# Pass 5 of a graph network: twelve destination tiles instead of ten summed from weighted blocks

## The edit

Two more destination tiles of pass 5 are weighted, and two fewer are sparse. The constants that follow from the list change with it.

```diff
-WEIGHTED = {0: DENSE[1:16:2], 5: DENSE[1::2]}
+WEIGHTED = {0: DENSE[1:16:2], 5: sorted(DENSE[1::2] + DENSE[4:16:8])}
```

## The program it belongs to

```python
def _L3_gnn_ref(x, edge_row, edge_col, edge_val, weight, learnable_diag, bias):
    gathered = edge_val[:, None] * x[edge_col]
    e1 = jax.ops.segment_sum(gathered, edge_row, num_segments=N_NODES)
    e2 = e1 * (learnable_diag + 1.0)
    e4 = x - e2
    return e4 @ weight + bias
...
x = _layernorm(x + _L3_gnn_ref(x, src, dst, edge_weight, ...), axis=-1)
```

## Where the time went without the edit

| what | value |
|---|---|
| median of 3 runs | 6144.3 us (6137.87 to 6165.89) |
| the profiled execution's own time | 6154.02 us |
| its span | 6152.4 us |
| PE (TensorE) busy | 5039.2 us, 82% |
| POOL (GpSimd) busy | 3744.4 us, 61% |
| DVE (VectorE) busy | 3758.3 us, 61% |
| ACT (ScalarE) busy | 1678.2 us, 27% |
| chain that ended last, by engine | PE 37%, POOL 20%, DVE 13%, issue 13%, DMA 10% |

### Its profile

The page is one execution under the profiler, slowest core; times in us unless marked ns, Lnnn a source line. Parts: engine busy times, 40 slices in busy tenths (PEclk is TensorE's granted clock), DMA queues, the critical chain, the costliest instruction groups (busy, mean ns, idle before and its releaser), DMA issues.

```text
span 6152.4 us, 104768 instructions
## 1 busy us (share of the span) xinstructions
PE 5039.2 (82%) x36004; PEld 4187.6 (68%) x36004; DVE 3758.3 (61%) x13502; ACT 1678.2 (27%) x4718; POOL 3744.4 (61%) x3737
## 2 busy tenths in 40 slices
PE   5878886699997999878888799950599986788887
PEld 3767675478775888757777688840588863577665
DVE  5676777377875899658787322242477756454543
ACT  3777776111111111112222100000233322233332
POOL 6766767677776777766666677743200023777776
PEclk8999998799998999989999899975799987899998
DMA  5443434677778888976666777751799962333333
GB/s 152 130 129 122 132 123 135 206 224 225 223 222 264 273 272 270 289 234 201 195 199 210 241 221 220 220 158 49 239 307 319 323 215 79 112 112 112 112 113 97
DMA packets 702174, 1180.93 MB, mean 192 GB/s; under 512 B 131306, under 2 KB 510312, under 8 KB 698924
## 3 DMA queue, kind: packets, MB, share of 16 engines
q0 software_dynamic: 212192, 625.22, 34.9%
q1 hardware_dynamic: 489450, 548.94, 27.4%
HBM read 1010.58 MB, written 164.46 MB: 191 GB/s over the span
## 4 chain that ended last, share of the span: by engine, by line
PE 37%; POOL 20%; DVE 13%; issue 13%; DMA 10%; ACT 5%; SPq 2%; DVEq 0%; ACTq 0%; POOLq 0%
POOL ring L2245 13%; PE PS L2340 12%; PE PS L2316 6%; POOL more L2245 5%; PE PS L2458 3%; PE PS L2319 3%; DMA ring<-expert_inputs 3%; PE PS L2402 2%; PE PS L2546 2%; PE PS L2555 2%; DMA pick<-dense_blocks 2%; PE PS L2362 2%; POOL expert_inputs L2260 2%; PE PS L2443 1%; ACT HH L2733 1%
## 5 line engine op out<-in xcount | busy, mean ns | idle before, releaser
L2245 POOL DMA_INDIRECT ring<-planes,REC x1566 | 1563.1, 998 | 650.0 <-issue 495.9
L2340 PE MATMUL PS<-HH,pick 128*128 128x256 bf16 (+1 forms) x7836 | 988.8, 276 | 82.5 <-DMA pick<-dense_blocks 47.4
L2340 PEld LDWEIGHTS PS<-HH,pick 128*128 128x128 bf16 x7836 | 767.3, 99 | 208.0 <-DMA pick<-dense_blocks 54.8
L2245 POOL DMA_INDIRECT ring<-in_x,REC x555 | 597.3, 1076 | 271.8 <-issue 147.2
L2319 PE MATMUL PS<-ring,pick 128*128 128x256 f32 x2160 | 629.1, 419 | 156.5 <-DMA ring<-table,REC 105.8
L2316 PE MATMUL PS<-ring,pick 128*128 128x256 bf16 (+1 forms) x4698 | 628.2, 276 | 71.1 <-DMA ring<-planes,REC 69.5
L2245 POOL DMA_INDIRECT ring<-table,REC x525 | 504.3, 961 | 261.6 <-issue 256.7
L2245 POOL DMA_INDIRECT more<-planes,REC x522 | 522.4, 1001 | 180.6 <-issue 149.9
L2319 PEld LDWEIGHTS PS<-ring,pick 128*128 128x128 f32 x2160 | 411.6, 204 | 305.8 <-DMA ring<-table,REC 139.4
L2316 PEld LDWEIGHTS PS<-ring,pick 128*128 128x128 bf16 x4698 | 451.3, 98 | 165.3 <-DMA ring<-planes,REC 89.1
L2340 PE MATMUL PS<-HH,ring 128*128 128x256 bf16 (+1 forms) x3924 | 513.5, 276 | 56.1 <-DMA ring<-dense_blocks 36.0
(11 more groups left out here) (362 smaller groups left out, 9163.6 us busy)
## 6 DMA issues: line engine op xcount, KB each, us to landing
HH<-in_L_gnn_w SPq DMA_DIRECT2D x280, 512.0 KB, 5.1
pick<-dense_blocks SPq DMA_DIRECT2D x480, 160.0 KB
ring<-dense_blocks SPq DMA_DIRECT2D x240, 160.0 KB
HH<-planes SPq DMA_DIRECT2D x64, 576.0 KB, 7.2
dense_blocks<-HH SPq DMA_DIRECT2D x20, 1568.0 KB, 6.1
planes<-pick SPq DMA_DIRECT2D x147, 192.0 KB
ring<-planes,REC POOLq DMA_INDIRECT x1566
expert_inputs<-VEC SPq DMA_DIRECT2D x41, 512.0 KB
```

What stands on the lines that cost most here:

```text
L2245: pool.indirect_dma_start(slot_row(k, slot, 0, RP if dense else D), None, planes[k] if dense else tables[k], bass.IndirectOffsetOnAxis(ap= ...
L2340: last = mm(bank(5 + n % 2, w), block, plane(m, t, w), start=t == 0 and m == 0, stop=t == NT - 1 and m == 2, skip_group_check=True)
```

## On the chip

New time over old: 0.992, so faster.

The kernel after took 6100.6 us (median of 6 runs, 6095.2 to 6112.2), the kernel before 6149.9 us in 6 runs, the three known ahead among them: ratio 0.992, 95% interval 0.9901 to 0.9939, some 49 us less. The profiled execution of after took 6095.6 us, its span is 6094.0 us.

A forecast was written before the change was run, and what follows sets the result against it. The prediction took GpSimd's issue of gathers to bound pass 5, with TensorE following. From 6144 us it took off 45 for gathers and added 8 for TensorE falling behind: 6107 us, range 6092 to 6136.

The forecast's parts named there:

- 36 fewer gathers: Pass 5: gathers set the pace; dropping two tiles of 18 gathers, 36 x 1.26, saves 45 us of GpSimd, all on the path.
- Extra TensorE work, "some 8 us lost": Pass 5: TensorE comes level with the gathers at 3.8 us a step; 8 us lost where it falls over four groups behind.
- The overstatement: Pass 5, TensorE: busy time of scattered bursts overstates what back-to-back products need; no size given.
- The slower way: Pass 5: TensorE waits half a microsecond at each of 156 positions, adding 78 us, about 6177 us; chance of slower 0.08.
- Saved compactions, counted as nothing: Expert stage: the two compactions that the change saves there were taken to be worth nothing.

## Review

### Why the prediction was right, and where a term was off

- **Main cause: 36 fewer gathers.** GpSimd issues one indirect gather of 128 rows per 1.26 us (0.96 us busy and a gap of 0.30 us, both means), and in the kernel after none of its waits for TensorE within pass 5 was longer than that gap (0.3 us). From the first gather to the last it took 886.1 us for 702 and 840.0 us for 666. The forecast was 45 us for this, and it measured 46.1. Two runs isolate it: with 36 unused gathers put back into the kernel after, the stretch from first to last was 884.4 us and the time back to 0.9989 of before; with 36 gathers left out of the kernel before, evenly, and nothing else changed, that stretch was 841.1 us and the time 0.9917 of before, as far as the change itself (0.992). A third excludes TensorE as the pace: with nearly half of the products with the finished weight blocks cut from the kernel after (126 us of TensorE busy time) nothing was gained (0.9927).
- **Extra TensorE work, "some 8 us lost": mis-sized, it cost nothing that shows.** The forecast put TensorE's step at 3.8 us after the change, level with the gathers. That came from busy time (3.3 us per step before, plus 0.5 us for the denser positions), and busy time of scattered bursts overstated it here. With a third of the gathers left out of the kernel after, TensorE ran the same 222 steps in 741.7 us, 3.34 us each on average and 3.45 us in the stretch where it never paused; in the kernel after the gathers leave it 3.78 us. The prediction named the overstatement and did not size it. It shows in the added work too: two swapped tiles were to add 53 us of busy time to TensorE and added 31 us (68 us more for weighted tiles, 37 us less for gathered rows).
- **How near the forecast came is in part luck.** It forecast 37 us less (45 saved, 8 lost) and 49 us were measured: 46.1 us of gathers and 3.2 us behind the last gather, where the forecast had no term. That 6107 us lies only 6 us from 6100.6 us comes from its starting value, a median of three runs (6144.3 us) that was 5.6 us below the median of six (6149.9 us).
- **The slower way did not happen.** The forecast's way to a slower kernel was half a microsecond of TensorE waiting in each of the 156 positions, for one-hots or for the copy out of PSUM. TensorE's idle time ahead of weighted products stayed at 0.0 us in the kernel after, although 13 positions lie in 17 steps instead of 22.
- **Saved compactions, counted as nothing: borne out by the times.** The kernel after with both put back took 0.9916 of before, no more than without them (0.992). The intervals of the two ratios (0.99 to 0.9931 and 0.9901 to 0.9939) leave some microseconds open, and so do single profiles of the stage, which vary by about 10 us; that the gathers alone, left out of before with all compactions kept, gave 0.9917 leaves little room for them.
- **What the forecast did not say: a gain in gathers is kept only if it is not bunched deeper than the ring.** When the 36 gathers were left out of before as two whole tiles, six groups at once, while TensorE still walked through all the steps of these tiles, pass 5 gained 17 us instead of 45: GpSimd met the end of its four-group ring and stood 12.9 and 15.5 us for TensorE. Left out evenly, with the same steps and products kept, the same number gained 45 us. In the change, the two tiles' steps go together with their gathers, and no such wait appears in its profile; that this is the reason was not tried by itself.

The Trainium skill's "Perfetto Trace Analysis", under "What 'DMA-bound' means", lists as a case of its own a kernel that is bound on the engine that issues the DMAs, whose profiled time is that of making descriptors and not of moving data. This case's trace agrees: the DMA engines were 40% busy while GpSimd issued gather after gather, and GpSimd's last gather ended at 6073.1 us, 4.0 us before TensorE could take its rows (6077.1 us, after a wait for that transfer). GpSimd's recorded gathers fill only 76% of the time; gaps of 0.30 us are the rest of its period, and no run here shows what happens in them. The same section of the Trainium skill says that large descriptors are what matters in that case. No run here enlarges them; what the trace shows is that the median issue took 946 ns with rows of 1,024 bytes (pass 5) as with rows of 1,536 bytes (passes 1 to 4).

### What to carry to other kernels

Where one engine issues small transfers with nothing but its own short gaps between them, count the issues it saves and multiply by its period; that gave 46 of the 49 us here. Do not read a follower's slack from its busy share: take away what it waits for in one run (here a third of the gathers left out), and the time that it then takes is its real need. And spread a producer's saving more finely than the ring is deep, or take the follower's steps away with it, for a saving in one lump deeper than the ring comes back as a wait.

### What the runs showed of the hardware that was not expected

TensorE at 94 to 96% busy and a granted clock of 0.98 to 1.00 still had 98 of 840 us to spare. Fed without gaps, it showed 100% and a clock of 1.00 and needed 3.45 us for a step that looked like 3.6 us (0.95 x 3.78). The same fp32 products of gathered rows showed 330.9 us of busy time when TensorE never waited for most of the pass, 370.8 us when packed between others in the kernel after, and 405.5 us when they stood apart, with half of the weighted products left out.
